# Graph-network stack on eight cores: the attention weights' scalings on GpSimd, the second half's transposed weights copied by the vector engine

## The chip, the cores and the metric

The kernel runs on the 8 cores of one Trainium2 chip, one batch element on each core. The time is device microseconds of the slowest core: the median of several runs (312.17 us for the kernel before, from 311.63 to 313.10 in three runs).

## The reference, cut to what matters

Four graph layers over 1024 nodes with 64 features, each behind a layer norm and a relu and each added to `x`. The change touches the third, an eight-headed graph attention whose mask is the sparse adjacency:

```
def gat_layer(x, graph, W, b):
    h = x @ W
    s = jnp.einsum('bnd,bmd->bnm', h, h) * graph
    s = jnp.where(s == 0.0, NEG_INF, s)
    a = jax.nn.softmax(s, axis=2)
    return jnp.einsum('bnm,bmd->bnd', a, h) + b
heads = jax.vmap(lambda W, b: gat_layer(flow_x, graph, W, b))(Wh, bh)
```

## The kernel before

All is fp32 unless a tile is marked bf16. Each layer is one stretch of the program, and within a stretch each engine has an instruction list written out by hand; engines meet through counting semaphores (`wait_ge` before an instruction, `then_inc` behind one). Nothing reorders: what stands ahead on an engine is done first.

The eight heads (lines 1052 to 1271) don't use the full 1024 by 1024 score matrix. Nodes are packed into groups of 16; for each group the at most 64 neighbours in each half of the nodes are gathered, so that a block is 128 rows (16 nodes times 8 heads) by 128 gathered columns. There are 32 pairs of such blocks, and the loop takes 4 pairs in each of its 8 steps (`STEPS` is 8, `WIDE` is 4). A step s has two halves, par 0 and par 1, each of 4 blocks, that is one bank of PSUM of 128 by 512. The work of a step is:

- S, the scores (L1062 and L1068, TensorE): 16 matmuls, the mask added by 8 more in bf16. The maximum of half 0 can start after the first four of the eight.
- the maximum (L1244, VectorE, "top"): the negated maximum of each block's rows, read from PSUM, one instruction for each half.
- E, the exponentials (L1166, ScalarE): 4 instructions for each half, each with its accumulated sum.
- R, the inverse of the sums (L1250, VectorE): 128 by 4 elements.
- M, the scaling of the weights by the inverse sums (L1252, VectorE): 128 by 512, both inputs and the output in SBUF, in place.
- T, 4 transposes of the scaled weights into PSUM (L1082, TensorE).
- C, the copy of the transposed weights to SBUF (L1175, ScalarE).
- V, the 16 matmuls with the gathered values (L1092, TensorE), one group for both halves.
- O, the copy of the step's result (L1181 by ScalarE for even steps, L1259 by VectorE for odd ones).

The lists, which set the order:

- TensorE (L1097 to L1106): S of step 0; then for s from 0 to 8: T of (s-1, half 1), S of s+1, T of (s, half 0), V of s-1.
- ScalarE (L1183 to L1192): for s from 0 to 9: E of (s, 0), C of (s-1, 1), E of (s, 1), C of (s, 0), and O of s-2 where s is even.
- VectorE (L1261 to L1270): the maxima of step 0; then for s from 0 to 9 and for each half: R and M of (s, half), the maximum of (s+1, half); and O of s-2 where s is odd.
- GpSimd has no work in this stretch. Its last instruction before is at L909, at 108 us.

The next stretch, the output layer of the attention, starts on TensorE when the last O is done (L1369 to L1375). The DMAs of SyncE at L1353, which bring back the adjacency for the last layer, wait for the last V (L1350).

The line that the change moves:

```
nc.vector.tensor_tensor(Pb[:, s % 2, par, :, :], Pb[:, s % 2, par, :, :],
                        rz[:, s, par, :].unsqueeze(2).to_broadcast([P, WIDE, COLS]), ALU.mult)
```

GpSimd has a product of the same form in the first layer, which the prediction uses: L327 and L333, 128 by 640 fp32 in SBUF, in place, times an operand that is broadcast along the last axis. Beside it VectorE runs L625 and L633 (one input in PSUM) and L639 (two inputs in SBUF).

Of the kernel before, what the change touches and what calls it, by code (L numbers as in the profile page):

```python
# [14 lines left out]
P = 128  # L15
# [15 lines left out]
COLS = QUADS * CAP  # L31
# [9 lines left out]
ALU = mybir.AluOpType  # L41
# [42 lines left out]
def gnn_stack(nc, x, adj_t, adj_n, w0, w1, out):  # L84
# [18 lines left out]
    with life:  # L103
        ps = life.enter_context(nc.psum_tensor("ps", [P, 8, HALF], fp32))
        bank = [ps[:, i, :] for i in range(8)]
# [24 lines left out]
        odd_n = sb("odd_n", [P, T])  # L130
# [86 lines left out]
        c = columns(w0_s, W0_COLS)  # L217
# [63 lines left out]
        with nc.Block() as block:  # L281
            @block.sync
            def _(eng):
                eng.dma_start(xs[:, :, :], x).then_inc(x_in, 16)
                eng.dma_start(w0_s[:, 0:W0_FIRST], w0[:, 0:W0_FIRST]).then_inc(w0a_in, 16)
                eng.dma_start(w0_s[:, W0_FIRST:], w0[:, W0_FIRST:]).then_inc(w0_in, 16)
                for i in range(T // CHUNK):
                    s = slice(i * CHUNK, (i + 1) * CHUNK)
                    eng.dma_start(adjT[:, s, :], adj_t[:, s, :]).then_inc(adj_in[i], 16)
                eng.dma_start(w1_s[:, :], w1).then_inc(w1_in, 16)  # L290
                for s in (x_in, w0a_in, w0_in, w1_in, *adj_in):
                    eng.wait_ge(s, 16)
# [525 lines left out]
        block = program.enter_context(nc.Block())  # L818
        with ExitStack():
# [93 lines left out]
            def _(eng):  # L913
# [37 lines left out]
                def choose(ks):  # L951
# [20 lines left out]
                  for i in range(2))  # L972


        WIDE = 4
        STEPS = BLOCKS // WIDE
        Pb, PT = (adjM[:, 4 * i:4 * i + 4, :].rearrange("p q n -> p (q n)").bitcast(fp32)
                  .rearrange("p (d a b c) -> p d a b c", d=2, a=2, b=WIDE) for i in range(2))
        sums, rz = (sb(n, [P, STEPS, 2, WIDE], scope=l2) for n in ("sums", "rz"))
        top_g = nmax[:, :].rearrange("p (s a b) -> p s a b", s=STEPS, a=2)  # L980
        q_ = sems("heads", "split1 rest split2 split3 y y_s y_v gathered xc_s xc_v far_p far_s far_v vt vt_s vt_v "
                           "scores top weights inverse normal turned turned_out values ot_s ot_v own odd_n")
        with ExitStack():
            @block.tensor
            def _(eng):
# [88 lines left out]
                def weights_turned(s, par):  # L1074
                    eng.wait_ge(q_["normal"], 2 * s + par + 1)
                    if s >= 1:
                        eng.wait_ge(q_["turned_out"], 2 * (s - 1) + par + 1)
                    elif par == 0:
                        eng.wait_ge(q_["vt_s"], STEPS // 2)
                        eng.wait_ge(q_["vt_v"], STEPS // 2)  # L1080
                    for i in range(WIDE):
                        mm = nc.tensor.transpose(bank[4 + par][:, i * P:(i + 1) * P], Pb[:, s % 2, par, i, :],  # L1082
                                                 ident[:, :])
                    mm.then_inc(q_["turned"], 1)

                def values(s):
                    eng.wait_ge(q_["turned_out"], 2 * (s + 1))
                    if s >= 2:
                        eng.wait_ge(q_["ot_s"] if s % 2 == 0 else q_["ot_v"], s // 2)
                    for i in range(WIDE):  # L1090
                        for par in range(2):
                            mm = nc.tensor.matmul(bank[6 + s % 2][half(par), i * P:(i + 1) * P],  # L1092
                                                  Vc[:, s * WIDE + i, half(par)], PT[:, s % 2, par, i, :],
                                                  start=True, stop=True)
                    mm.then_inc(q_["values"], 1)
# [33 lines left out]
            @block.scalar  # L1129
            def _(eng):  # L1130
                ln_scalar(eng, ln, 1)
                nc.scalar.preload_act_table(ACT.Exp)

                def far_out(k):
                    eng.wait_ge(q_["far_p"], k + 1)
                    dst, src = far_to(k)
                    nc.scalar.activation(dst, src, ACT.Copy).then_inc(q_["far_s"], 1)
                far_out(0)
                eng.wait_ge(ln["normal"], 4)
                nc.scalar.activation(p1[:, :, :], hn[:, :, :], ACT.Copy).then_inc(q_["split1"], 1)  # L1140
                ln_transposed(eng, ln, 6, 1)
                eng.wait_ge(q_["rest"], 1)
                nc.scalar.activation(p2[:, :, :], xr[:, :, :], ACT.Copy).then_inc(q_["split2"], 1)
                for h in range(0, HEADS, 2):
                    eng.wait_ge(q_["y"], h + 1)
                    dst, src = y_to(h)
                    nc.scalar.activation(dst, src, ACT.Copy).then_inc(q_["y_s"], 1)
                far_out(2)
                for o in range(OCTS):
                    eng.wait_ge(q_["gathered"], QUADS * o + 1)  # L1150
                    dst, src = gathered_to(QUADS * o)
                    nc.scalar.activation(dst, src, ACT.Copy).then_inc(q_["xc_s"], 1)
                    if o >= 1:
                        eng.wait_ge(q_["vt"], 2 * o - 1)
                        dst, src = turned_to(2 * o - 2)
                        nc.scalar.activation(dst, src, ACT.Copy).then_inc(q_["vt_s"], 1)
                eng.wait_ge(q_["vt"], 2 * OCTS - 1)
                dst, src = turned_to(2 * OCTS - 2)
                nc.scalar.activation(dst, src, ACT.Copy).then_inc(q_["vt_s"], 1)

                def weights(s, par):
                    eng.wait_ge(q_["top"], 2 * s + par + 1)
                    if s >= 2:
                        eng.wait_ge(q_["turned"], 2 * (s - 2) + par + 1)
                    for i in range(WIDE):
                        nc.scalar.activation(Pb[:, s % 2, par, i, :],  # L1166
                                             bank[2 * (s % 2) + par][:, i * COLS:(i + 1) * COLS], ACT.Exp,
                                             bias=top_g[:, s, par, i:i + 1], accum_out=sums[:, s, par, i:i + 1])\
                            .then_inc(q_["weights"], 1)

                def weights_turned(s, par):
                    eng.wait_ge(q_["turned"], 2 * s + par + 1)
                    if s >= 2:
                        eng.wait_ge(q_["values"], s - 1)
                    nc.scalar.activation(PT[:, s % 2, par, :, :].rearrange("p b c -> p (b c)"), bank[4 + par],  # L1175
                                         ACT.Copy).then_inc(q_["turned_out"], 1)

                def sums_out(s):
                    eng.wait_ge(q_["values"], s + 1)
                    dst, src = sums_to(s)  # L1180
                    nc.scalar.activation(dst, src, ACT.Copy).then_inc(q_["ot_s"], 1)  # L1181

                for s in range(STEPS + 2):  # L1183
                    if s < STEPS:
                        weights(s, 0)
                    if 1 <= s <= STEPS:
                        weights_turned(s - 1, 1)
                    if s < STEPS:
                        weights(s, 1)
                        weights_turned(s, 0)  # L1190
                    if s >= 2 and s % 2 == 0:
                        sums_out(s - 2)  # L1192

            @block.vector
            def _(eng):
# [46 lines left out]
                def top(s, par):  # L1242
                    eng.wait_ge(q_["scores"], 2 * s + par + 1)
                    nc.vector.tensor_reduce(top_g[:, s, par, :],  # L1244
                                            bank[2 * (s % 2) + par].rearrange("p (b c) -> p b c", b=WIDE),
                                            X, ALU.max, negate=True).then_inc(q_["top"], 1)

                def normalised(s, par):
                    eng.wait_ge(q_["weights"], 2 * WIDE * s + WIDE * (par + 1))
                    nc.vector.reciprocal(rz[:, s, par, :], sums[:, s, par, :]).then_inc(q_["inverse"], 1)  # L1250
                    eng.wait_ge(q_["inverse"], 2 * s + par + 1)
                    nc.vector.tensor_tensor(Pb[:, s % 2, par, :, :], Pb[:, s % 2, par, :, :],  # L1252
                                            rz[:, s, par, :].unsqueeze(2).to_broadcast([P, WIDE, COLS]), ALU.mult)\
                        .then_inc(q_["normal"], 1)

                def sums_out(s):
                    eng.wait_ge(q_["values"], s + 1)
# [5 lines left out]
                for s in range(STEPS + 2):  # L1263
                    for par in range(2):
                        if s < STEPS:
                            normalised(s, par)
                        if s + 1 < STEPS:
                            top(s + 1, par)
                    if s >= 2 and s % 2 == 1:
                        sums_out(s - 2)  # L1270
                st.wait()
# [538 lines left out]
```

## Time and profile before

| what | value |
|---|---|
| median of the runs (3), lowest and highest | 312.17 us, 311.63 and 313.10 us |
| the profiled execution | 313.7 us |
| its span on its slowest core, core 3 | 312.1 us |
| spans of the eight cores | 307.6 to 312.1 us |
| mean granted TensorE clock of the cores | 0.851 (core 3) to 0.878 |
| busy on core 3: TensorE, VectorE, ScalarE, GpSimd | 228.3, 192.0, 110.7, 27.0 us |

The profiled execution's 313.7 us are its span of 312.1 us and 1.6 us around it. All rows below are of core 3, with times in us from the start of its span. A granted clock of 1.00 is 2.4 GHz, one of 0.50 is 1.2 GHz.

### The profile page before, as it was taken

The numbers are of one execution on the slowest core, as the hardware profiler recorded it, in microseconds if no ns is written. First come the engines' busy times: TensorE is split into PE (matmuls) and PEld (weight loads), VectorE is DVE, ScalarE is ACT, GpSimd is POOL, SyncE is SP. The second block draws the span as 40 slices with busy tenths as digits, with TensorE's granted clock in tenths as the row PEclk, the third lists the DMA queues.
The fourth block names the chain that finished last, engine by engine and source line by source line (L and its number), as shares of the span: only waits on it lengthen the run. The fifth ranks groups of instructions, "written<-read, shape, count | busy, mean of one in ns | idle before, by whom it ended". The sixth has DMA issues, their size and how long they took to land.

```text
span 312.1 us, 5225 instructions; the slowest of 8 cores (307.6 to 312.1 us)
## 1 busy us (share of the span) xinstructions
PE 228.3 (73%) x1800; PEld 126.1 (40%) x1800; DVE 192.0 (62%) x446; ACT 110.7 (35%) x270; POOL 27.0 (9%) x48
## 2 busy tenths in 40 slices
PE   0777477641355688988799997888779977986483
PEld 0334453220021652435465555777552223554331
DVE  3688937999281639785629526677625548854421
ACT  3021002222114071440621325899925536660100
POOL 3000006665000400000000000000000000000000
PEclk9999558796555559999999999799958999999569
DMA  7999900000000000000000000000009600000001
GB/s 162 303 330 254 160 19 0 3 0 1 5 3 0 0 2 1 1 2 0 2 2 2 1 2 0 2 1 2 2 6 286 250 0 0 0 2 1 1 3 39
DMA packets 2052, 14.45 MB, mean 46 GB/s; under 512 B 224, under 2 KB 224, under 8 KB 736
## 3 DMA queue, kind: packets, MB, share of 16 engines
q1 hardware_dynamic: 1872, 11.90, 12.4%
q0 software_dynamic: 144, 2.10, 4.1%
q8 instruction: 19, 0.31, 0.4%
q14 instruction: 17, 0.14, 0.2%
HBM read 15.83 MB, written 0.26 MB: 52 GB/s over the span
## 4 chain that ended last, share of the span: by engine, by line
PE 46%; DVE 10%; ACT 5%; issue 5%; DVEq 0%; ACTq 0%
PE ps L870 7%; PE ps L1032 7%; PE ps L1375 3%; PE ps L1366 3%; PE ps L210 3%; PE ps L1082 3%; PE ps L1413 3%; DVE Sel L1499 2%; PE ps L1012 2%; PE ps L1092 2%; PE ps L1062 2%; PE ps L840 2%; ACT adjM L1166 2%; PE ps L1402 1%; PE ps L996 1%
## 5 line engine op out<-in xcount | busy, mean ns | idle before, releaser
L1166 ACT ACTIVATE adjM<-ps,nmax 128x128 f32<-128x128 f32 x64 | 22.8, 386 | 2.1 <-DVE nmax L1244 2.1
L870 PE MATMUL ps<-adjT,hn 128*64 128x512 f32 x96 | 21.9, 609 | 0.2 <-DVE hn L934 0.2
L1032 PE MATMUL ps<-Sel,p 128*64 128x512 bf16 x192 | 21.3, 380 | 0.0
L1484 DVE SCALAR_TENSOR_TENSOR Sel<-Sel 128x512 f32<-128x512 f32 x16 | 10.4, 689 | 9.5 <-ACT Sel L1445 9.3
L1082 PE MATMUL ps<-ident,adjM 128*128 128x128 f32 x64 | 11.0, 298 | 6.9 <-DVE adjM L1252 6.9
L468 ACT ACTIVATE ee<-zz,neg_one 128x640 f32<-128x640 f32 x8 | 6.6, 829 | 23.8 <-DVE zz L633 23.8
L1032 PEld LDWEIGHTS ps<-Sel,p 128*64 128x64 bf16 x192 | 10.6, 110 | 9.8 <-issue 0.6
L1166 ACT ACTIVATION_READ_ACCUMULATOR adjM<-ps,nmax 128x1 f32 x64 | 14.5, 226 | 0.0
L1445 ACT ACTIVATE Sel<-ps,w_s 128x512 f32<-128x512 f32 x16 | 10.1, 684 | 11.6 <-PE ps L1375 11.6
L953 DVE TENSOR_SCALAR Sel<-pos 128x512 bf16<-128x512 bf16 x64 | 13.1, 286 | 0.1
L870 PEld LDWEIGHTS ps<-adjT,hn 128*64 128x64 f32 x96 | 7.2, 142 | 14.6 <-issue 14.5
L427 PE MATMUL ps<-G,sel 128*128 128x64 bf16 x80 | 7.1, 210 | 7.9 <-DVE zz L633 7.9
L427 PEld LDWEIGHTS ps<-G,sel 128*128 128x128 bf16 x80 | 6.2, 109 | 15.9 <-issue 15.9
L327 POOL TENSOR_TENSOR dd<-dd,beta 128x640 f32<-128x640 f32 x8 | 10.1, 1258 | 26.7 <-DVE dd L625 26.7
L1244 DVE TENSOR_REDUCE nmax<-ps 128x4 f32<-128x512 f32 x16 | 10.9, 685 | 2.4 <-PE ps L1068 2.4
L1252 DVE TENSOR_TENSOR adjM<-adjM,rz 128x512 f32<-128x512 f32 x16 | 11.1, 692 | 1.7
L1175 ACT ACTIVATE adjM<-ps 128x512 f32<-128x512 f32 x16 | 9.7, 605 | 5.1 <-PE ps L1082 5.1
L1366 PE MATMUL ps<-Sel,w_s 128*64 128x512 f32 x32 | 11.0, 609 | 0.4 <-DVE Sel L1484 0.4
L1375 PE MATMUL ps<-OT,w_s 64*128 64x512 f32 x32 | 10.6, 754 | 0.9 <-DVE OT L1259 0.9
L1082 PEld LDWEIGHTS ps<-ident,adjM 128*128 128x128 f32 x64 | 7.3, 150 | 9.6 <-issue 9.4
L1092 PE MATMUL ps<-adjM,adjT 128*64 128x128 f32 x128 | 10.3, 312 | 1.0 <-ACT adjM L1175 1.0
L210 PE MATMUL ps<-adjT,hWi 128*64 128x512 f32 x32 | 11.0, 772 | 0.0
(305 smaller groups left out, 489.3 us busy)
## 6 DMA issues: line engine op xcount, KB each, us to landing
adjT<-adj_t SPq DMA_DIRECT2D x8, 1024.0 KB, 13.8
adj<-adj_n POOLq DMA_DIRECT2D x1, 2048.0 KB, 17.6
w_s<-w SPq DMA_DIRECT2D x1, 1701.0 KB, 26.0
w_s<-w SPq DMA_DIRECT2D x1, 960.5 KB, 7.6
w_s<-w SPq DMA_DIRECT2D x1, 257.0 KB, 3.4
xs<-x SPq DMA_DIRECT2D x1, 256.0 KB, 3.1
out<-adj SPq DMA_DIRECT2D x1, 256.0 KB, 2.8
```

Source lines behind the costliest of these rows:

```text
L210: mm = nc.tensor.matmul(dst[half(par), :], src[:, q, :], adjT[:, q, par * HALF:(par + 1) * HALF], start=q == 0, stop=q == T - 1)
L427: nc.tensor.matmul(dst, sel[:, k, j * P:(j + 1) * P], G1[:, 0:F], start=True, stop=False)
L870: mm = nc.tensor.matmul(bank[1][half(par), :], hn[:, q, :], adjT[:, q, par * HALF:(par + 1) * HALF], start=False, stop=q == T - 1, skip_gr ...
L953: nc.vector.tensor_scalar(Sel[:, :, k, :], pos[:, :].rearrange("p (o b) -> p o b", b=8), float(k + 1), None, ALU.is_equal)\
L1032: mm = nc.tensor.matmul(bank[u][half(par), :], part[:, q, :], Sel[:, g0, :, :], start=i == 0 and j == 0, stop=i == TT - 1 and j == 2)
L1082: mm = nc.tensor.transpose(bank[4 + par][:, i * P:(i + 1) * P], Pb[:, s % 2, par, i, :], ident[:, :])
L1092: mm = nc.tensor.matmul(bank[6 + s % 2][half(par), i * P:(i + 1) * P], Vc[:, s * WIDE + i, half(par)], PT[:, s % 2, par, i, :], start=True ...
L1166: nc.scalar.activation(Pb[:, s % 2, par, i, :], bank[2 * (s % 2) + par][:, i * COLS:(i + 1) * COLS], ACT.Exp, bias=top_g[:, s, par, i:i + ...
L1244: nc.vector.tensor_reduce(top_g[:, s, par, :], bank[2 * (s % 2) + par].rearrange("p (b c) -> p b c", b=WIDE), X, ALU.max, negate=True).the ...
L1252: nc.vector.tensor_tensor(Pb[:, s % 2, par, :, :], Pb[:, s % 2, par, :, :], rz[:, s, par, :].unsqueeze(2).to_broadcast([P, WIDE, COLS]), A ...
L1366: mm = nc.tensor.matmul(bank[7][half(par), :], w_out[:, h, :], leaky[:, i % 4, :], start=h == 0, stop=h == HEADS - 1)
L1375: nc.tensor.matmul(bank[i % 4], wh[half(par), h, :], OT[half(par), h, :], start=True, stop=True).then_inc(h_["cat"], 1)
```

## The change

The scalings M leave VectorE and are done by GpSimd, which waits for the inverse sums and signals TensorE as VectorE did. The copies C of half 1 leave ScalarE and are done by VectorE; in its list the copy of (s-1, 1) stands behind the maximum of (s+1, 0) and ahead of R of (s, 1). The copies of the two halves get a semaphore each, `turned_out` and `turned_v`, and T and V wait on them accordingly. The inverse R stays on VectorE. Arithmetic, buffers and the list of TensorE are as before.

```diff
                 def weights_turned(s, par):
                     eng.wait_ge(q_["normal"], 2 * s + par + 1)
                     if s >= 1:
-                        eng.wait_ge(q_["turned_out"], 2 * (s - 1) + par + 1)
+                        eng.wait_ge(q_["turned_out"] if par == 0 else q_["turned_v"], s)
...
                 def values(s):
-                    eng.wait_ge(q_["turned_out"], 2 * (s + 1))
+                    eng.wait_ge(q_["turned_out"], s + 1)
+                    eng.wait_ge(q_["turned_v"], s + 1)
...
                 for s in range(STEPS + 2):
                     if s < STEPS:
                         weights(s, 0)
-                    if 1 <= s <= STEPS:
-                        weights_turned(s - 1, 1)
                     if s < STEPS:
                         weights(s, 1)
                         weights_turned(s, 0)
                     if s >= 2 and s % 2 == 0:
                         sums_out(s - 2)
+
+            @block.gpsimd
+            def _(eng):
+                for s in range(STEPS):
+                    for par in range(2):
+                        eng.wait_ge(q_["inverse"], 2 * s + par + 1)
+                        nc.gpsimd.tensor_tensor(Pb[:, s % 2, par, :, :], Pb[:, s % 2, par, :, :],
+                                                rz[:, s, par, :].unsqueeze(2).to_broadcast([P, WIDE, COLS]), ALU.mult)\
+                            .then_inc(q_["normal"], 1)
 
             @block.vector
...
                 def normalised(s, par):
                     eng.wait_ge(q_["weights"], 2 * WIDE * s + WIDE * (par + 1))
                     nc.vector.reciprocal(rz[:, s, par, :], sums[:, s, par, :]).then_inc(q_["inverse"], 1)
-                    eng.wait_ge(q_["inverse"], 2 * s + par + 1)
-                    nc.vector.tensor_tensor(Pb[:, s % 2, par, :, :], Pb[:, s % 2, par, :, :],
-                                            rz[:, s, par, :].unsqueeze(2).to_broadcast([P, WIDE, COLS]), ALU.mult)\
-                        .then_inc(q_["normal"], 1)
+
+                def weights_turned(s, par):
+                    eng.wait_ge(q_["turned"], 2 * s + par + 1)
+                    if s >= 2:
+                        eng.wait_ge(q_["values"], s - 1)
+                    nc.vector.tensor_copy(PT[:, s % 2, par, :, :].rearrange("p b c -> p (b c)"), bank[4 + par])\
+                        .then_inc(q_["turned_v"], 1)
...
                             normalised(s, par)
                         if s + 1 < STEPS:
                             top(s + 1, par)
+                        if 1 <= s <= STEPS and par == 0:
+                            weights_turned(s - 1, 1)
                     if s >= 2 and s % 2 == 1:
                         sums_out(s - 2)
```

## Rows read from the trace of the kernel before

**Rows 1.** Busy time by engine in stretches; then granted clock, DMA share, GB/s.
```profile
54.00:58.00 4.00, 1.75 (x24) 0.85 (x24) 4.00 (x4) 0.83 (x1) 2.95 (x3) 1.00 0.02 4
...
196.00:198.00 2.00, 2.00 (x15) 1.67 (x15) 0.79 (x3) 2.00 (x12) 0.00 (x0) 0.50 0.03 8
...
206.60:215.30 8.70, 7.80 (x100) 6.23 (x98) 6.57 (x13) 8.25 (x38) 0.00 (x0) 1.00 0.01 2
```

**Rows 2.** Timeline of the loop: start, duration, engine, line, operation, tiles, [idle before].
```profile
201.12 0.63 PE L1082 MATMUL ps<-ident,adjM 128*128 128x128 f32 x4 [0.24 <-DVE adjM L1252]
...
209.42 0.68 DVE L1244 TENSOR_REDUCE nmax<-ps 128x4 f32<-128x512 f32 x1
...
209.76 0.63 PE L1082 MATMUL ps<-ident,adjM 128*128 128x128 f32 x4 [0.23 <-DVE adjM L1252]
210.02 0.68 DVE L1259 COPY OT<-ps 128x512 f32<-128x512 f32 x1
...
210.32 1.16 PE L1062 MATMUL ps<-adjT,Y 64*128 64x128 f32 x16
...
211.92 0.69 DVE L1244 TENSOR_REDUCE nmax<-ps 128x4 f32<-128x512 f32 x1 [0.20 <-PE ps L1068]
...
212.63 0.18 DVE L1250 RECIPROCAL rz<-sums 128x4 f32<-128x4 f32 x1
...
212.92 0.69 DVE L1252 TENSOR_TENSOR adjM<-adjM,rz 128x512 f32<-128x512 f32 x1
...
213.87 0.63 PE L1082 MATMUL ps<-ident,adjM 128*128 128x128 f32 x4 [0.23 <-DVE adjM L1252]
...
218.46 0.63 PE L1082 MATMUL ps<-ident,adjM 128*128 128x128 f32 x4 [0.23 <-DVE adjM L1252]
...
222.43 0.37 ACT L1166 ACTIVATE adjM<-ps,nmax 128x128 f32<-128x128 f32 x1
```

**Rows 3.** Timeline of the loop's first step.
```profile
194.21 0.24 ACT L1166 ACTIVATION_READ_ACCUMULATOR adjM<-ps,nmax 128x1 f32 x1
...
195.75 1.09 PE L1082 MATMUL ps<-ident,adjM 128*128 128x128 f32 x4 [0.64 <-DVE adjM L1252]
...
199.29 0.69 DVE L1244 TENSOR_REDUCE nmax<-ps 128x4 f32<-128x512 f32 x1 [1.00 <-PE ps L1068]
```

**Rows 4.** The chain that ended last, its pieces at the loop's end.
```profile
224.04 0.19 DVE rz L1250
...
225.26 0.63 PE ps L1082 x4
...
228.80 0.60 ACT adjM L1175
...
231.73 0.70 DVE OT L1259
```

**Rows 5.** Timeline of GpSimd: its product in the first layer, a small fill.
```profile
1.62 0.09 POOL L301 MEMSET eps_col<- 128x1 f32 x1
...
51.14 1.26 POOL L327 TENSOR_TENSOR dd<-dd,beta 128x640 f32<-128x640 f32 x1 [1.29 <-DVE dd L625]
53.23 1.26 POOL L333 TENSOR_TENSOR ee<-ee,wgt 128x640 f32<-128x640 f32 x1 [0.82 <-DVE ee L639]
54.44 1.26 POOL L327 TENSOR_TENSOR dd<-dd,beta 128x640 f32<-128x640 f32 x1
...
77.53 1.26 POOL L333 TENSOR_TENSOR ee<-ee,wgt 128x640 f32<-128x640 f32 x1 [1.22 <-DVE ee L639]
```

**Rows 6.** Timeline of VectorE in the first layer, beside GpSimd.
```profile
51.65 1.44 DVE L639 SCALAR_TENSOR_TENSOR ee<-ee,zz 128x640 f32<-128x640 f32 x1
53.01 0.81 DVE L625 TENSOR_TENSOR dd<-hW,ps 128x640 f32<-128x640 f32 x1
...
74.09 0.81 DVE L639 SCALAR_TENSOR_TENSOR ee<-ee,zz 128x640 f32<-128x640 f32 x1
...
78.89 1.24 DVE L644 TENSOR_REDUCE acc<-ee 128x64 f32<-128x640 f32 x1 [0.34 <-POOL ee L333]
```

More of the change, by code:

```diff
@@ L981, in gnn_stack @@
         q_ = sems("heads", "split1 rest split2 split3 y y_s y_v gathered xc_s xc_v far_p far_s far_v vt vt_s vt_v "
-                           "scores top weights inverse normal turned turned_out values ot_s ot_v own odd_n")
+                           "scores top weights inverse normal turned turned_out turned_v values ot_s ot_v own odd_n")
         with ExitStack():
```

## The prediction, on record before the changed kernel was run

> **What bounds the kernel now.** I read the busy time by stretches first, then the timeline of the heads' loop, then the chain that ended last, and for prices the first layer, where GpSimd already does such a product. Below, T(3,1) is the transposes of step 3, half 1, and so on for the letters of the list above.
>
> In the two steps from 206.6 to 215.3 us ScalarE is busy 8.25 of 8.70 us, TensorE 7.80, VectorE 6.57, GpSimd not at all [rows 1]. So ScalarE looks like the bound, and taking its copies of half 1 away looks like a gain of up to TensorE's slack, 8.70 - 7.80 = 0.90 us for two steps. But no engine is full, and who waits for whom sets the pace. T(3,1), T(4,1) and T(5,1) start at 209.76, 213.87 and 218.46 [rows 2]: 4.11 and 4.59 us. From T(1,1) at 201.12 to T(5,1) it is 17.34 us, 4.335 us a step [rows 2].
>
> The short one, 4.11 us, is a ring over two engines' lists: T(3,1) at 209.76, S(5) behind it at 210.32 (0.56), the maximum of (5,0) at 211.92 (1.60), R(4,1) at 212.63 (0.71), M(4,1) at 212.92 (0.29), T(4,1) at 213.87 (0.95, of it 0.69 for M and 0.26 for the signal) [rows 2]. It closes because R and M of half 1 stand behind that maximum in VectorE's list, the maximum needs S, and S stands behind the preceding T. The long steps are ScalarE's, which then has an O as well. The reader is to see that the ring has only 4.335 - 4.11 = 0.23 us of slack a step.
>
> **The change part by part.**
>
> *The copy C(s-1,1) on VectorE* goes right into the ring: behind the maximum of (s+1,0), ahead of R(s,1). It waits for nothing there, since its T was finished before S began. No row shows this copy on VectorE, but O of the same size, PSUM to SBUF, is 0.68 us, and its neighbour follows 0.60 after a reduction of the same size and duration (209.42 to 210.02) [rows 2]. I take 0.60 on the ring for the copy and 0.60 for the maximum ahead of it; 0.69 would be the upper end. Queued behind it are R(s,1), so M(s,1) and T(s,1), and the maximum of (s+1,1); ScalarE waits for the latter only.
>
> *The scaling M on GpSimd.* 16 of them, one after another, about 5 us apart for two: its throughput is no matter, its duration is. The product of 128x640 takes 1.26 us there, and a following one starts 1.21 after (53.23 to 54.44); a fill of one column takes 0.09 [rows 5]. With 0.09 fixed, 512 columns are 0.09 + 0.8 x 1.17 = 1.03 us, which I take since the form is the same; wholly proportional it is 1.01, wholly fixed 1.26, and VectorE's own 0.69 [rows 2] is the lower end.
>
> The Trainium skill, "GPSIMD Engine Reference", section "Elementwise — side-by-side cycle accounting", has the two-input product 1.96 times slower than VectorE's; against this case's 0.69 that would be an estimated 1.35 us, and 0.32 us more on each of the seven M of the sum below, some 2.3 us more in all. The trace has 1.26 for a tile a quarter larger, so the rows decide.
>
> *The signals.* R ends and GpSimd starts: L639 ended at 53.09 and L333 started at 53.23, 0.14 [rows 5, 6], against 0.11 within VectorE (R's 0.29 less its 0.18). From GpSimd to TensorE no row shows it; GpSimd to VectorE is 0.10 (77.53 + 1.26 to 78.89) [rows 5, 6] and VectorE to TensorE 0.26 [rows 2]. I take 0.25; the other end is 0.10.
>
> *Contention.* L639 with two SBUF inputs takes 0.81 alone (74.09) but 1.44 beside GpSimd's product (51.65, where that runs until 52.40); L625 with one input in PSUM keeps 0.81 beside it (53.01) [rows 5, 6]. What VectorE has left in the loop reads PSUM, but for R, of 128x4, which by the schedule below never falls on an M. I add nothing; an R held up now and then would cost parts of 1 us.
>
> *The new ring.* 0.56 + 1.60 + 0.60 (maximum) + 0.60 (C) + 0.18 (R) + 0.14 + 1.03 (M) + 0.25 = 4.96 us a step. The other loop, through ScalarE: E(s,0) to T(s,0) is 2.83 now (222.43 to 225.26) [rows 2, 4], 3.21 with the longer M and signal (0.34 + 0.04), then T 0.63, 0.15 and C at most 0.60: 4.59, and 0.60 more every other step for O, 4.89 on the mean. It stays under the ring. TensorE's work is 3.90 a step. So the steps go at the ring's 4.96, and what ScalarE gave up turns into its waiting.
>
> *Filling.* E(0,1) ends at 194.45 [rows 3]; 0.10, R 0.18, 0.14, M 1.03, 0.25 put T(0,1) at 196.15 instead of 195.75. From there to the maximum of (2,0) it is 3.54 as now (199.29) [rows 3]; it is slow because the granted clock is 0.50 here [rows 1]. Then 0.60 + 0.60 + 0.18 + 0.14 + 1.03 + 0.25 = 2.80 put T(1,1) at 202.49, against 201.12: +1.37.
>
> *Four steps* to T(5,1): 4 x (4.96 - 4.335) = +2.50.
>
> *Emptying.* From T(5,1) to E(7,0) the path is S(7), T(6,0), C(6,0), O(4), on engines and in an order that the change leaves alone: 3.97 as now. Behind E(7,0): signal and M of (7,0) +0.04 and +0.34, V(6), T(7,1), and C(7,1), which is 0.69 on VectorE instead of 0.60 [rows 2, 4]: +0.47. The last O starts at 231.73 now [rows 4].
>
> Sum: 1.37 + 2.50 + 0.47 = **+4.3 us**, with seven M in it (steps 0 to 5 of half 1, and (7,0)) and five C. What follows, the output layer, its DMAs and the last layer, hangs on the last V and O and moves with them. The profiled execution would go from a span of 312.1 and a time of 313.7 us to 316.4 and 318.0; on the median of 312.17, 1.5 us lower, the same sum gives **316.5 us**, 1.4% slower.
>
> Bounds: M at 1.26 and C and maximum at 0.69 give 7 x 0.23 + 10 x 0.09 = +2.5 (319.0); a signal of 0.10 takes off 7 x 0.15 = 1.0, M at 0.69 takes off 2.4, together 313.1.
>
> **The rivals.**
>
> *ScalarE's relief pays* (faster): if the ring cost less than I think, the steps would go at TensorE's 3.90, and the four steps with their neighbours give 5 x (4.335 - 3.90) = 2.2 us: 310.0. For it: ScalarE's 8.25 of 8.70 [rows 1]. Against: the ring without M is 3.93, so even under 4.335 it comes only with an M below 0.4 us, less than VectorE itself needs. 0.06.
>
> *Nearly no change*: M costs no more than on VectorE and signals in 0.10, the ring is 4.47, and the sum 4.3 - 2.4 - 1.0 = +0.9: 313.1. It needs GpSimd's rows to overstate; the spacing of 1.21 speaks against it [rows 5]. 0.12.
>
> *TensorE's clock falls in the loop*: TensorE would be busy 3.90 of 4.96 us, 79%, where it is 90% now. At 0.50 T to S is 1.02 and S to the maximum 2.52 (3.54 in rows 3, of which rows 1 show the clock), so a step becomes 6.3; three such steps cost 4.1 more: 320.6. For it: TensorE at 0.50 from 196 to 198, behind an idle stretch. Against: from 54 to 58 us TensorE was busy 1.75 of 4.00 and kept 1.00 [rows 1]. 0.08.
>
> **How the numbers follow.** The forecast has the remaining 0.74. About 0.5%, 1.6 us, is what a measurement of this kernel tells from no change. Faster 0.06, same 0.12 (313.1 is inside), slower 0.74 + 0.08 = 0.82. The range is 313.5 to 319.0 us: it takes in the bounds but the joint lower end, and leaves the two ends' rivals out.
>
> **What would show it.** In the profile after: T(s,1) to T(s+1,1) at 4.9 to 5.0 us in the middle of the loop, without the alternation of 4.11 and 4.59; M near 1.03 us; VectorE in a row maximum, copy, R; V waiting for VectorE's copy; E waiting longer for the maxima or behind C; ScalarE's share in the loop near 7.0 us for two steps of 9.9 (8.25 less two copies of 0.60). Wrong would be steps under 4.4 us, an M under 0.8 or over 1.3, a maximum or copy made longer beside GpSimd, or a granted clock under 1.00 from 203 to 222 us.

## The result, and the profile after

The changed kernel takes 315.65 us (median of 6 runs, 314.69 to 316.45) where the kernel before takes 312.66 in the same measurement: a ratio of 1.0088, with an interval from 1.0058 to 1.0118. It is slower by 2.8 us, 1.8 to 3.7; +4.3 was forecast. The two profiled spans differ by less, 313.7 against 312.1 us: the loop is 2.5 us longer on the slowest core, but the stretch ahead of it, which the change leaves alone, happened to be 1.0 us shorter (190.6 us to the first exponential, 191.6 on core 3 of the kernel before).

The page of the changed kernel, its slowest core, core 4: the span, the busy times, and the group of GpSimd's scalings.

```profile
span 313.7 us, 5233 instructions; the slowest of 8 cores (311.5 to 313.7 us)
## 1 busy us (share of the span) xinstructions
PE 225.1 (72%) x1800; PEld 124.5 (40%) x1800; DVE 185.4 (59%) x438; ACT 106.6 (34%) x262; POOL 43.8 (14%) x64
...
L1198 POOL TENSOR_TENSOR adjM<-adjM,rz 128x512 f32<-128x512 f32 x16 | 16.7, 1041 | 106.0 <-DVE rz L1258 106.0
```

VectorE and ScalarE are each relieved (192.0 and 110.7 us of work before), and the kernel is slower all the same. M takes 1.04 us on GpSimd. One turn of the ring in the changed kernel's timeline of core 4, to be held against [rows 2]:

```profile
211.66 0.63 PE L1082 MATMUL ps<-ident,adjM 128*128 128x128 f32 x4
...
212.22 1.16 PE L1062 MATMUL ps<-adjT,Y 64*128 64x128 f32 x16
...
213.82 0.69 DVE L1252 TENSOR_REDUCE nmax<-ps 128x4 f32<-128x512 f32 x1 [1.98 <-PE ps L1068]
214.43 0.68 DVE L1264 COPY adjM<-ps 128x512 f32<-128x512 f32 x1
...
215.03 0.17 DVE L1258 RECIPROCAL rz<-sums 128x4 f32<-128x4 f32 x1
...
215.34 1.04 POOL L1198 TENSOR_TENSOR adjM<-adjM,rz 128x512 f32<-128x512 f32 x1 [2.31 <-DVE rz L1258]
215.37 1.09 PE L1093 MATMUL ps<-adjM,adjT 128*64 128x128 f32 x16 [0.97 <-DVE adjM L1264]
...
216.64 0.63 PE L1082 MATMUL ps<-ident,adjM 128*128 128x128 f32 x4 [0.18 <-issue]
```

T(3,1) to T(4,1) is 4.98 us here: 0.56, 1.60, 0.61 for the maximum, 0.60 for the copy, 0.31 for R and the signal, 1.30 for M and its signal. The reader is to see that VectorE idles 1.98 us and then does maximum, copy and R without a gap, while GpSimd has idled 2.31 us for that R. V waits 0.97 us for the copy, which by then costs nothing, since T has to wait for M anyway. The same over two steps, and two short stretches of the loop's first steps (busy time of PE, PEld, DVE, ACT and POOL, then the granted clock, DMA share and GB/s):

```profile
206.69:216.64 9.95, 7.65 (x97) 6.23 (x97) 4.86 (x11) 7.27 (x37) 4.16 (x4) 1.00 0.01 2
196.00:198.00 2.00, 2.00 (x17) 1.79 (x16) 0.18 (x1) 2.00 (x12) 0.89 (x1) 0.50 0.03 8
200.00:202.00 2.00, 1.75 (x19) 1.61 (x20) 0.76 (x3) 1.92 (x10) 1.04 (x1) 0.72 0.00 0
```

Two steps take 9.95 us instead of 8.70 [rows 1], ScalarE works 7.27 of them (near 7.0 was forecast) and waits for the rest, and TensorE's clock stays at 1.00 there.

### The profile page after: what moved, and what is told of

Its sections match the earlier page's. It is cut to its first block, busy times and chain, and to the rows that moved or that the text cites. A ratio compares the mean times of both kernels' runs of the same rounds, so it can differ in the third digit from the quotient of the medians.

```text
span 313.7 us, 5233 instructions; the slowest of 8 cores (311.5 to 313.7 us)
## 1 busy us (share of the span) xinstructions
PE 225.1 (72%) x1800; PEld 124.5 (40%) x1800; DVE 185.4 (59%) x438; ACT 106.6 (34%) x262; POOL 43.8 (14%) x64
## 3 DMA queue, kind: packets, MB, share of 16 engines
q1 hardware_dynamic: 1872, 11.90, 11.9%
## 4 chain that ended last, share of the span: by engine, by line
PE 46%; DVE 10%; ACT 5%; issue 4%; POOL 1%; DVEq 0%; ACTq 0%; POOLq 0%
PE ps L870 7%; PE ps L1032 7%; PE ps L210 3%; PE ps L1379 3%; PE ps L1062 3%; PE ps L1426 2%; PE ps L1082 2%; PE ps L1388 2%; DVE Sel L1512 2%; PE ps L1012 2%; PE ps L1093 2%; PE ps L840 2%; PE ps L1068 1%; DVE adjM L1264 1%; PE ps L1415 1%
## 5 line engine op out<-in xcount | busy, mean ns | idle before, releaser
L1198 POOL TENSOR_TENSOR adjM<-adjM,rz 128x512 f32<-128x512 f32 x16 | 16.7, 1041 | 106.0 <-DVE rz L1258 106.0
L1252 DVE TENSOR_REDUCE nmax<-ps 128x4 f32<-128x512 f32 x16 | 10.8, 679 | 11.0 <-PE ps L1068 11.0
L1167 ACT ACTIVATION_READ_ACCUMULATOR adjM<-ps,nmax 128x1 f32 x64 | 14.6, 228 | 0.0
L1032 PEld LDWEIGHTS ps<-Sel,p 128*64 128x64 bf16 x192 | 10.6, 110 | 9.8 <-issue 0.6
L1458 ACT ACTIVATE Sel<-ps,w_s 128x512 f32<-128x512 f32 x16 | 10.0, 685 | 11.1 <-PE ps L1388 11.1
L327 POOL TENSOR_TENSOR dd<-dd,beta 128x640 f32<-128x640 f32 x8 | 10.1, 1260 | 26.5 <-DVE dd L625 26.5
L1093 PE MATMUL ps<-adjM,adjT 128*64 128x128 f32 x128 | 9.2, 286 | 6.2 <-DVE adjM L1264 6.2
L870 PEld LDWEIGHTS ps<-adjT,hn 128*64 128x64 f32 x96 | 7.2, 142 | 14.6 <-issue 14.5
L333 POOL TENSOR_TENSOR ee<-ee,wgt 128x640 f32<-128x640 f32 x8 | 10.1, 1259 | 7.5 <-DVE ee L639 7.5
L639 DVE SCALAR_TENSOR_TENSOR ee<-ee,zz 128x640 f32<-128x640 f32 x8 | 10.7, 1335 | 0.0
L1093 PEld LDWEIGHTS ps<-adjM,adjT 128*64 128x64 f32 x128 | 7.4, 143 | 8.0 <-issue 8.0
L210 PE MATMUL ps<-adjT,adj 128*64 128x512 f32 x32 | 9.9, 784 | 0.9 <-DVE adj L1334 0.9
```

The costliest lines, as they stand in the source:

```text
L210: mm = nc.tensor.matmul(dst[half(par), :], src[:, q, :], adjT[:, q, par * HALF:(par + 1) * HALF], start=q == 0, stop=q == T - 1)
L639: nc.vector.scalar_tensor_tensor(ee[:, i % RING, :, :], ee[:, i % RING, :, :], 1.0, zz[:, i % RING, :, :], ALU.min, ALU.max).then_inc(k_[" ...
L870: mm = nc.tensor.matmul(bank[1][half(par), :], hn[:, q, :], adjT[:, q, par * HALF:(par + 1) * HALF], start=False, stop=q == T - 1, skip_gr ...
L1032: mm = nc.tensor.matmul(bank[u][half(par), :], part[:, q, :], Sel[:, g0, :, :], start=i == 0 and j == 0, stop=i == TT - 1 and j == 2)
L1167: nc.scalar.activation(Pb[:, s % 2, par, i, :], bank[2 * (s % 2) + par][:, i * COLS:(i + 1) * COLS], ACT.Exp, bias=top_g[:, s, par, i:i + ...
L1198: nc.gpsimd.tensor_tensor(Pb[:, s % 2, par, :, :], Pb[:, s % 2, par, :, :], rz[:, s, par, :].unsqueeze(2).to_broadcast([P, WIDE, COLS]), A ...
```

## The experiments

All cores' timelines were read the same way in every kernel, in three lengths: *filling* from the first exponential to T(1,1), the *step*, a quarter of T(1,1) to T(5,1), and *emptying* from T(5,1) to the end of the last O. In us, the range over the eight cores; the last column is the ratio to the kernel before with its 95% interval.

| kernel | filling | step | emptying | all three | ratio |
|---|---|---|---|---|---|
| before | 9.6 to 10.8 | 4.33 | 12.2 on six cores, 13.9 on 3 and 4 | 40.2 to 40.9 | 1 |
| the change | 10.5 to 11.2 | 4.98 | 12.3 | 42.7 to 43.5 | 1.0088 [1.0058, 1.0118] |
| x_m_only | 10.1 to 11.1 | 4.62 to 4.74 | 14.3 to 14.7 | 43.2 to 44.2 | 1.0105 [1.0074, 1.0136] |
| x_c_only | 10.2 to 11.0 | 4.73 | 12.0 | 41.1 to 41.9 | 1.0027 [1.0005, 1.0049] |
| x_c_ahead | 9.9 to 11.1 | 4.57 to 4.68 | 14.6 to 15.1 | 43.1 to 44.4 | 1.0096 [1.0063, 1.0128] |
| x_o_ahead | 10.6 to 10.8 | 4.17 to 4.19 | 12.9 to 13.3 | 40.4 to 40.6 | 1.0001 [0.9984, 1.0019] |
| x_fill | 10.6 to 11.3 | 4.32 | 12.2 on three, 13.3 on five | 40.6 to 41.3 | 1.0027 [1.0002, 1.0052] |
| x_drain | 9.5 to 10.8 | 4.32 to 4.42 | 12.7 on six, 14.1 and 15.1 | 40.6 to 43.2 | 1.0049 [1.0012, 1.0085] |
| x_warm | 8.9 | 4.35 | 12.3 | 38.5 | 0.9922 [0.9895, 0.9950] |
| x_warm_after | 9.5 | 4.98 | 12.4 | 41.8 | 1.0034 [1.0009, 1.0059] |
| x_longer_1 | 11.6 to 11.9 | 5.33 | 12.5 on five, 14.2 on three | 45.4 to 47.4 | 1.0233 [1.0201, 1.0266] |
| x_longer_0 | 10.5 to 10.8 | 4.97 to 5.09 | 13.8 to 15.4 | 44.6 to 46.3 | 1.0181 [1.0149, 1.0214] |
| x_warm_o | 8.9 | 4.19 | 12.0 | 37.6 | 0.9892 [0.9866, 0.9919] |

On the median of the eight cores the change lengthens filling by 0.43 us, the four steps by 2.58 and emptying by 0.05, 3.1 us in all; the kernel's time shows 2.8.

### One part of the change at a time

x_m_only, against the change: the copies of half 1 back on ScalarE. (In this run, the next two, x_fill and x_drain two predicates say where each M and C is done, as shown at x_fill; the diffs of the three give what results, cut to the lines that matter.)

```diff
                     if s < STEPS:
                         weights(s, 0)
+                    if 1 <= s <= STEPS:
+                        weights_turned(s - 1, 1)
                     if s < STEPS:
                         weights(s, 1)
```

> Only the scalings M are moved to GpSimd; the copies C of half 1 stay on ScalarE. My theory (two loops of waits, the longer one sets the step): the ring through VectorE's list is 0.56 + 1.60 + 0.71 + 0.32 + 1.04 + 0.25 = 4.5 us, but the loop through ScalarE (E, R, M, T, C of half 0, and O every other step) becomes 4.7, so T to T over two steps is about 9.4 us and the kernel is 1.8 to 2.6 us slower than before: most of the change's cost without its second part. Rival (the costs of the two parts add, each on the one ring): M costs 0.35 us a step, the step is 4.35 + 0.35 at most only if nothing hides it and the copy has the rest; then this kernel and the one with the copy alone add up to the whole change, 2.9 us, about 1.4 each.

x_c_only, against the change: M back on VectorE, behind R.

```diff
                     nc.vector.reciprocal(rz[:, s, par, :], sums[:, s, par, :]).then_inc(q_["inverse"], 1)
+                    eng.wait_ge(q_["inverse"], 2 * s + par + 1)
+                    nc.vector.tensor_tensor(Pb[:, s % 2, par, :, :], Pb[:, s % 2, par, :, :],
...
```

> Only the copies C of half 1 are moved to VectorE, behind the maximum of (s+1,0); M stays on VectorE. My theory: the ring becomes 0.56 + 1.60 + 0.60 + 0.60 + 0.29 + 0.69 + 0.25 = 4.6 to 4.7 us where it was 4.11, over the 4.35 of before; about 1.3 to 1.6 us slower than before, and the alternation of 4.11 and 4.59 is gone. With the kernel that moves M alone the two sum to clearly more than the whole change's 2.9. Rival (ScalarE's load sets the pace): its relief shows here undisturbed by GpSimd, and the kernel is 1 to 2 us faster than before.

The steps came out at 4.62 to 4.74 and at 4.73 us, as the two loops' sums say. In time they are 3.3 and 0.8 us slower, where 1.8 to 2.6 and 1.3 to 1.6 were expected: the first misses upwards, because its emptying is 2.3 us longer than the change's, the second downwards, because no core has the 13.9 us of before and its emptying, 12.0, is 0.26 us below even the other six. That the move of the copies pays by itself is refuted: without GpSimd in it, it makes each step 0.40 us longer. It relieves ScalarE and lengthens the ring at once, so it doesn't weigh the relief alone; no run has the copies ahead of the maximum with M left on VectorE. But 0.33 and 0.40 a step add up to 0.73, near the 0.645 of both together, so these two runs alone don't tell two loops from one.

### The copy's place in VectorE's list

x_c_ahead, against the change:

```diff
+                        if 1 <= s <= STEPS and par == 0:
+                            weights_turned(s - 1, 1)
                         if s + 1 < STEPS:
                             top(s + 1, par)
-                        if 1 <= s <= STEPS and par == 0:
-                            weights_turned(s - 1, 1)
```

> The change with one thing moved: VectorE's copy C(s-1,1) stands ahead of the maximum of (s+1,0) instead of behind it, where it runs while TensorE makes the scores. My theory: the copy leaves the ring (4.97 to about 4.4), but the loop through ScalarE with GpSimd's M takes over at 4.7, so the gain is small: steps of 4.6 to 4.8 instead of 4.97, the kernel 0.5 to 1.3 us faster than the change and still 1.6 to 2.5 slower than before. Rival (the copy's place is the whole fault): it comes to within 0.5 us of before. Rival (only M's length matters): it is as slow as the change.

With the copy's 0.60 us out of the ring a step should be 4.38 if there were only the ring. It is 4.57 to 4.68: another loop takes over. So the copy's place is 0.3 to 0.4 us of each of these steps, but not the whole fault. The last two of the four take 4.46 to 4.50 and 4.97 to 5.03 us, here and in x_m_only, 4.74 on the mean, so in a longer loop the place would be worth an estimated 0.24. The kernel gained nothing in time (1.0096 against 1.0088) where 0.5 to 1.3 us were expected: emptying gave it back, 14.6 to 15.1 us instead of 12.3.

### Lengthening GpSimd's part, in one half or the other

```diff
                         eng.wait_ge(q_["inverse"], 2 * s + par + 1)
+                        if par == 1:
+                            nc.gpsimd.memset(p1[:, 0:6, :], 0.0)
                         nc.gpsimd.tensor_tensor(Pb[:, s % 2, par, :, :], Pb[:, s % 2, par, :, :],
```

> The changed kernel with a fill of 384 bf16 columns (about 0.35 us) on GpSimd ahead of each M of half 1, after its wait for R. My theory: M of half 1 is in the ring that sets the step, so every step grows by the whole fill, 4.98 to about 5.3 us, and the kernel is 2 to 2.5 us slower than the change. Rival (GpSimd's part is hidden in the middle of the loop): steps stay at 4.98.

> The same fill ahead of each M of half 0 instead. My theory: M of half 0 is only in the loop through ScalarE, which is at 4.7 us and has 0.25 of slack under 4.98, so most of the fill is hidden: steps of 5.0 to 5.1 us, the kernel 0.2 to 0.8 us slower than the change. Rival (both halves' M are on the path alike): as much slower as with the fill ahead of half 1.

The fill takes 0.42 us and moves M by 0.38 (205.93 to 206.31 in the timeline). In half 1 each step grew by 0.35 us, to 5.33, on every core; in half 0 by at most 0.11. M of half 1 is in the loop that sets the step, M of half 0 isn't. The chain that ended last shows the other loop, once the fill in half 0 has made it as long (x_longer_0, core 3; start, length, engine, what):

```profile
198.67 1.52 ACT adjM L1167 x8
...
204.01 1.53 ACT adjM L1167 x8
205.63 0.19 DVE rz L1260
205.93 0.42 POOL p L1199
206.35 1.01 POOL adjM L1200
207.35 0.25 issue
207.60 0.64 PE ps L1082 x4
208.48 0.27 issue
208.88 2.92 ACT adjM L1167 x16
```

It goes from E of half 0 over R, GpSimd and T back to ScalarE, 4.87 us here and 5.34 in the step before, which has an O. Without the fill's 0.38 the mean of the two is 4.73, which is what the change has, below its ring of 4.98. In time both missed upwards, 4.5 us slower than the change for half 1 and 3.0 for half 0, where 2 to 2.5 and 0.2 to 0.8 were expected: again emptying, 14.2 on three cores and 13.8 to 15.4 on all. For half 0 the clock is not the whole reason: on five cores it stays at 1.00 and emptying still takes 13.8 to 14.0, T(6,1) to T(7,1) being 5.1 to 5.3 us instead of 3.7.

### Ahead of and behind the steps

x_fill has the change in its first steps alone, x_drain in its last, by two predicates that say where M and C are done (shown for x_fill; x_drain has `s > 6` in both):

```diff
+        def on_g(s, par):
+            return s < 2
+
+        def on_v(s):
+            return s < 1
```

> The change in the loop's first steps only: M of steps 0 and 1 on GpSimd and C(0,1) on VectorE; all else as before. The prediction's step says that filling costs 1.37 us. My theory now: 0.31 of it comes ahead of T(0,1) and must be there; from T(0,1) to T(1,1) most cores run TensorE at a granted clock of 0.50, where its own work (transposes, scores and values) fills the time and hides the longer way over VectorE and GpSimd, so that stretch stays at 6.4 to 6.7 us and filling costs 0.3 to 0.6. Rival (the prediction's term is right and the difference is elsewhere): 1.4 us. Steps after T(2,1) at 4.35, the emptying as before.

> The change in the last step only: M(7,0) and M(7,1) on GpSimd, C(7,1) on VectorE; all else as before. The prediction has 0.47 us for it. My theory now: T(7,0) comes 0.4 us later, which makes TensorE's idle stretch ahead of it longer (2.07 to 2.5 us), so its granted clock falls to 0.50 in more cores than the two of before, and the emptying is 0.4 us longer where it doesn't fall and 1.5 to 2.5 longer where it does: 0.4 to 2 us slower. Rival (emptying costs nothing, since the whole change had T(5,1) to the last O at 12.32 against 12.27 on the six undisturbed cores): no difference.

x_fill: 4.52 instead of 4.21 us to T(0,1), then 6.1 to 6.7 to T(1,1), about what six cores had before; 0.8 us slower in all, above the expected 0.3 to 0.6, as on five cores the clock fell in emptying. The predicted 1.37 is refuted for those six cores. x_drain: emptying is 12.72 on six cores, 0.45 above 12.27, which is the predicted 0.47; on two it is 14.1 and 15.1, and the kernel is 1.5 us slower.

The windows of TensorE's clock show most of what does it. Kernel before, core 0, then core 3 (columns as above):

```profile
192.00:194.00 2.00, 0.43 (x4) 0.42 (x4) 1.56 (x5) 1.53 (x10) 0.00 (x0) 1.00 0.00 0
...
199.00:200.00 1.00, 1.00 (x8) 0.67 (x8) 0.90 (x3) 0.15 (x1) 0.00 (x0) 0.50 0.00 0
225.00:229.00 4.00, 2.28 (x24) 1.70 (x25) 1.63 (x4) 2.49 (x9) 0.00 (x0) 1.00 0.00 2
```

```profile
192.00:194.00 2.00, 0.53 (x8) 0.35 (x7) 0.79 (x3) 2.00 (x14) 0.00 (x0) 1.00 0.00 0
...
199.00:200.00 1.00, 1.00 (x16) 0.83 (x15) 0.71 (x2) 0.15 (x3) 0.00 (x0) 1.00 0.00 0
225.00:229.00 4.00, 3.38 (x24) 2.51 (x24) 1.49 (x4) 1.62 (x8) 0.00 (x0) 0.63 0.00 2
```

Both cores idle 1.5 us of the two from 192 and then run at 0.50, that is 1.2 GHz. Core 3, the one the prediction was read from, is back at 1.00 by 199 and is at 0.63 in emptying; core 0, like five others, is still at 0.50 at 199 and at 1.00 in emptying. x_m_only, whose emptying is 2.3 us longer, has on core 0:

```profile
224.00:226.00 2.00, 0.00 (x0) 0.00 (x0) 0.18 (x1) 2.00 (x12) 1.04 (x1) 1.00 0.00 0
228.00:230.00 2.00, 1.48 (x9) 0.74 (x6) 0.00 (x0) 0.37 (x1) 0.00 (x0) 0.50 0.00 0
```

TensorE waits for M(7,0) and does nothing from 224 to 226; behind that it is at 0.50. The clock is not all of the 2.3 us: T(5,1) to T(7,0), still at 1.00, is 7.57 us there and 7.07 in the change.

### Keeping TensorE busy

If idle stretches cost the clock, work in them that nobody needs gives it back. x_warm is the kernel before with four such matmuls, x_warm_after the changed kernel with the same:

```diff
                     if s + 1 < STEPS:
                         scores(s + 1)
+                    if s == 0:
+                        eng.wait_ge(q_["vt_s"], STEPS // 2)
+                        eng.wait_ge(q_["vt_v"], STEPS // 2)
+                    for _ in range(FILL_FIRST if s == 0 else FILL_LAST if s == STEPS - 1 else 0):
+                        nc.tensor.matmul(bank[5 if s == 0 else 0], ident[:, :], hT[:, :], start=True, stop=True)
                     if s < STEPS:
                         weights_turned(s, 0)
```

> The kernel before with four matmuls of 128x512 that compute nothing needed: two ahead of T(0,0) and two ahead of T(7,0), where TensorE waits about 2 us each time. My theory (the granted clock falls behind those idle stretches, on every core in the filling and on cores 3 and 4 in the emptying): with them the clock stays at 1.00, T(0,1) to T(1,1) takes 4.5 to 5.4 us instead of 6.46, T(5,1) to the last O 12.3 on all cores instead of 13.9 on the worst, and the kernel is 1.5 to 3 us faster. Rival (the clock falls for a reason that this doesn't touch, or later): within 0.5 us of before, and the slow stretch only moves.

> The changed kernel with the same four matmuls. If the clock is what hid the filling's cost, it comes out here: the kernel with them against the unchanged one with them is slower by the sum of the waits, 0.3 + 0.5 to 0.7 + 2.6 + 0.4 = 3.8 to 4.0 us, near the predicted 4.3 and more than the 3.0 without them. Rival (the filling's term was simply too large): the same 3.0 us as without them.

The windows of x_warm, core 0:

```profile
191.00:193.00 2.00, 1.44 (x6) 0.42 (x4) 1.90 (x4) 1.24 (x7) 0.00 (x0) 1.00 0.00 0
194.00:196.00 2.00, 1.55 (x24) 1.25 (x24) 1.08 (x3) 2.00 (x12) 0.00 (x0) 1.00 0.03 8
196.00:198.00 2.00, 1.73 (x21) 1.38 (x22) 1.58 (x4) 1.83 (x10) 0.00 (x0) 1.00 0.00 0
```

As expected, the clock stays at 1.00 through the whole loop on every core, T(0,1) to T(1,1) is 4.66 to 4.76 us, and the kernel is 2.4 us faster than before. With it the eight cores agree within 0.2 us in all three lengths, and so the change can be read undisturbed: 41.76 - 38.53 = 3.2 us in the loop, 0.31 to T(0,1), 0.31 to T(1,1), 2.5 in four steps, 0.11 in emptying. In time the pair differs by 3.5 us (1.0034 against 0.9922), between the expected 3.8 to 4.0 and the rival's 3.0, and the intervals are too wide to choose. The loop's length speaks for the rival: 3.2 us with the clock held, 3.1 without. So the clock hides only 0.2 us of filling's cost, which is 0.62 us at the full clock and not 1.37. The timelines of core 0 from T(0,1) to T(1,1), x_warm and then x_warm_after, show why the longer way costs only 0.31 there:

```profile
193.27 0.63 PE L1083 MATMUL ps<-ident,adjM 128*128 128x128 f32 x4 [0.64 <-DVE adjM L1258]
...
195.10 0.69 DVE L1258 TENSOR_TENSOR adjM<-adjM,rz 128x512 f32<-128x512 f32 x1
195.70 0.68 DVE L1250 TENSOR_REDUCE nmax<-ps 128x4 f32<-128x512 f32 x1
...
197.93 0.63 PE L1083 MATMUL ps<-ident,adjM 128*128 128x128 f32 x4 [0.23 <-DVE adjM L1258]
```

```profile
196.01 0.63 PE L1083 MATMUL ps<-ident,adjM 128*128 128x128 f32 x4 [0.52 <-POOL adjM L1204]
...
198.18 0.69 DVE L1258 TENSOR_REDUCE nmax<-ps 128x4 f32<-128x512 f32 x1 [0.31 <-PE ps L1069]
...
200.99 0.63 PE L1083 MATMUL ps<-ident,adjM 128*128 128x128 f32 x4
```

Behind the maximum of (2,0) the way to T(1,1) grew from 2.23 to 2.81 us. Ahead of it M(1,0) no longer stands in VectorE's list, so that this maximum comes 2.17 instead of 2.43 us behind T(0,1): here VectorE's relief pays back nearly half.

### A faster version

x_o_ahead, the kernel before with ScalarE's result copy moved:

```diff
                         weights(s, 1)
-                        weights_turned(s, 0)
                     if s >= 2 and s % 2 == 0:
                         sums_out(s - 2)
+                    if s < STEPS:
+                        weights_turned(s, 0)
```

> The kernel before, with ScalarE's copy O of the result (even steps) ahead of C(s,0) instead of behind it; GpSimd does nothing. My theory: before, the loop through ScalarE is 4.1 us plus 0.49 in every other step for O, and the mean is 4.35; with O in the time in which ScalarE waits for T(s,0), it is out of that loop, both steps come near 4.1 to 4.2, and the kernel is 0.9 to 1.1 us faster than before (0.3%). Rival (ScalarE's sum of work, 8.25 of 8.70 us, is the bound): nothing changes, since its work is the same.

The step went from 4.33 to 4.17 to 4.19 as expected, with ScalarE's work the same, so its sum of work was not the bound. The time did not move, where 0.9 to 1.1 us less was expected: the clock fell behind the wait for M(7,0) on all eight cores, and emptying took back 0.7 to 1.0 us. x_warm_o has both, and a little more in TensorE's last waits, one such matmul ahead of V(7) and one behind it (`idle_work` issues matmuls as in x_warm, with so many columns):

```diff
                     if s + 1 < STEPS:
                         scores(s + 1)
+                    if s == 0:
...
+                        idle_work(5, 2, HALF)
+                    if s == STEPS - 1:
+                        idle_work(0, 2, 416)
...
                 def values(s):
+                    if s == STEPS - 1:
+                        idle_work(0, 1, 320)
...
```

> The kernel before with ScalarE's O ahead of C(s,0) and with matmuls that compute nothing needed in TensorE's idle stretches: two of 512 columns ahead of T(0,0), two of 416 ahead of T(7,0), one of 320 ahead of V(7) and one behind it. My theory: O's move alone brought the steps to 4.18 but the clock fell in the emptying and took the gain; with the clock kept, both gains stand: first exponential to last O in about 37.6 us (38.5 with the matmuls alone, 40.3 before), and the kernel is 3 to 4 us faster than before. Rival (the clock's gain and the step's gain don't add, or the added matmuls stand in the way): 309.9 us as with the matmuls alone, or slower.

37.6 us from first exponential to last O, 2.7 less than before, on all cores; the kernel is at 0.9892 of the one before, 3.4 us faster and the fastest here. Against x_warm (0.9922) the intervals overlap; the loop's length, 0.9 us shorter, is what shows the second gain.

## Why the prediction was right or wrong, point by point

- **The bound.** Right: waits in a ring set the steps (x_longer_1: 0.38 us more on GpSimd in half 1 made every step 0.35 longer), and ScalarE's sum of work does not (x_o_ahead shortened them with the same work).
- **The new ring, 4.96 us.** Measured 4.98; four steps +2.50, measured +2.6. M at 1.03 was 1.04, the copy 0.60 as taken, GpSimd to TensorE 0.26. That the slack in the loop through ScalarE is small is shown by x_c_ahead and x_longer_0; the 4.89 given for it was too high, x_m_only and x_c_ahead settle at 4.74.
- **M's price.** The Trainium skill's ratio ("GPSIMD Engine Reference", "Elementwise — side-by-side cycle accounting") would have given an estimated 1.35 us; the trace has 1.04 against 0.69 us, a ratio of 1.5.
- **Contention.** None, as forecast: beside M the maximum takes 0.66 to 0.69 us and VectorE's copies from PSUM 0.68 to 0.69. The Trainium skill, "SBUF — State Buffer", "Who interferes with whom", lets a VectorE instruction with at most one SBUF input and outside its two-port modes run beside GpSimd; the trace agrees.
- **Filling, +1.37.** This step failed in size: +0.4 on the median of the cores. The 0.40 ahead of T(0,1) was 0.31. The rest was read from core 3, where the clock was back at 1.00 by 199 us, so that the old path was short (5.37 us) and the new one came out 0.97 longer. The new path was right: 2.80 us from the maximum of (2,0) to T(1,1) was forecast, cores 4 and 5 have 2.91 and 2.81. The old one was not that of most cores: 1.83 us on core 3, but 2.72 on core 0, where TensorE at 0.50 was busy without a wait up to T(1,1). So six cores of before had 6.4 to 6.6 us from T(0,1) to T(1,1), and the change's 6.0 to 6.7 hardly differ. x_warm_after against x_warm has 0.31 there at the full clock, so even without the slow clock 0.97 was too much.
- **Emptying, +0.47.** Failed as well, measured about +0.05 against the six cores at 1.00. At that clock V(6) is short and does not cover M(7,1), so T(7,1) waited for M(7,1) before. In the change the copy C(6,1) no longer stands between E(7,0) and E(7,1), M(7,1) is done in time, and T(7,1) follows V(6) at once. On core 0 T(7,0) comes 0.30 us later behind T(5,1) (7.07 instead of 6.77), and T(7,0) to T(7,1) is 1.59 instead of 1.89 us, which gives it back. Two runs bear it out: x_drain, which leaves C(6,1) on ScalarE, keeps 1.88 and has the 0.45, and x_c_only, which moves the copies alone, has 1.63 and an emptying 0.26 us shorter than before. It is a gain from ScalarE's relief that core 3, with its slow V(6), hid. The timelines of core 0 at this place, the kernel before and then the changed one:

```profile
225.41 0.63 PE L1082 MATMUL ps<-ident,adjM 128*128 128x128 f32 x4 [2.04 <-DVE adjM L1252]
...
225.97 1.09 PE L1092 MATMUL ps<-adjM,adjT 128*64 128x128 f32 x16
...
226.35 0.69 DVE L1252 TENSOR_TENSOR adjM<-adjM,rz 128x512 f32<-128x512 f32 x1
...
227.30 0.63 PE L1082 MATMUL ps<-ident,adjM 128*128 128x128 f32 x4 [0.24 <-ACT adjM L1175]
```

```profile
228.34 0.63 PE L1082 MATMUL ps<-ident,adjM 128*128 128x128 f32 x4 [1.47 <-POOL adjM L1198]
228.45 1.04 POOL L1198 TENSOR_TENSOR adjM<-adjM,rz 128x512 f32<-128x512 f32 x1 [0.36 <-DVE rz L1258]
228.90 1.09 PE L1093 MATMUL ps<-adjM,adjT 128*64 128x128 f32 x16
...
229.93 0.66 PE L1082 MATMUL ps<-ident,adjM 128*128 128x128 f32 x4
```

M(7,1) ends at 227.04 in the first, 0.26 us ahead of T(7,1); the profile names the ScalarE copy that ended 0.03 us later, C(7,0), for which T(7,1) doesn't wait. The wait ahead of T(7,0) is 1.47 us in the change and 2.04 before, as T(6,1) comes later against E(7,0) in the change. It is tempting to see in that why none of the change's cores lost the clock there, but the wait's length doesn't sort the kernels: with 1.75 us in x_o_ahead all eight cores lost it, with 1.12 in x_longer_1 three, with 2.47 in x_drain two. Why the change kept it stays open.
- **The baseline.** The kernel before had two cores with a slow emptying, 1.6 us longer, one of them the slowest; the changed kernel had none. As the same two had a filling 1.0 us shorter, their loops are only 0.6 us longer than the others', 40.9 against 40.2 to 40.3. This is one execution of each; in the changed kernel's others the mean granted clock of single cores goes down to 0.848, which may be such an emptying. A fall of the clock in the steps themselves, the third rival, did not come, not even in x_longer_1 with its 5.33 us.

That the clock, not chance alone, separates the kernels' emptyings is shown by the windows and by x_warm. Which cores it falls on in one given execution stays open: in the kernel before and in x_fill these were the cores on which it had come back early in filling (two and five), in x_drain and x_longer_1 others too.

## What to carry to other kernels

Before moving work to an idle engine, write down the rings of waits through the hand-written lists with what stands ahead in each: one instruction in the wrong place of a relieved list lengthens its ring by its whole length, a slower engine by its difference where its product closes the ring, and each step grows by what then stands above the next longest loop. A profile of one core holds that core's clock; read the same stretch on the others before taking a fill or drain term from it. Where TensorE waits and then has work that others wait for, cheap matmuls in the wait can be worth more than the rescheduling: here four of them gave 2.4 us, and O's move 0.9 of the loop's length on top.

## What the runs showed of the hardware

- TensorE's granted clock fell to 0.50 behind the waits of filling on every core of every kernel but the three with added matmuls, and stayed there for some 3 to 7 us although TensorE was then busy nearly all the time. The Trainium skill, "TensorE: Matmul & The Clock Gate", "What's actually happening", calls the throttled state the default, from which activity releases the array; x_warm agrees, 1.00 throughout the filling with 1.44 instead of some 0.5 us of work in two.
- It stayed at 1.00 in steps in which TensorE was busy 7.65 of 9.95 us.
- GpSimd's product scales with its size: 1.26 us for 640 columns, 1.04 for 512. A fill of 384 bf16 columns in front moves it by 0.38 us.
